# The down projection walks its column chunks backwards for the second half of the tokens

## The chip, the cores and the metric

The kernel runs on the 8 cores of one Trainium2 chip. Each core works on its own batch element and has its own copy of the weights in memory; the cores exchange nothing. The metric is the device time of the slowest core, in microseconds (us), as a median over runs.

## The reference

The input is x of shape (8, 2048, 2048); each core takes one 2048 x 2048 slice. The hidden size of the feed-forward block is 5632.

```
xn = layernorm(x)
s  = attn(layernorm(xn), W_in, W_out) + xn      # K and V rotated; A is a sum over tokens of cos_sim(K) * cos_sim(V)
g  = silu( qlinear( silu(qlinear(xn, wq_gate)) * qlinear(xn, wq_up), wq_down ) )
x  = x + s * g
qlinear(x, wq, scale): W = (wq - 128) * scale[:, None]; x @ W.T
```

The weights of the feed-forward block come as 32-bit integers from 0 to 255. What matters here is the last product: h (2048 tokens x 5632) times Wd (5632 x 2048), followed for each element by silu, a product with s and a sum with x.

## The kernel before

The program of each core has five stages, one after another on TensorE: K and V (L765, L775), Q with the token sum (L807, L789), the output projection of the attention (L836), gate and up (L854, L859), and the down projection (L870). Each engine has its own instruction list, written out in program order; they meet at semaphores. Transfers are issued by SP (SyncE) and by POOL (GpSimd). There is no scheduler.

**How the down projection is tiled.** A tile t (0 to 63) is 128 tokens by 512 output columns: 44 matmuls of 128x512, summed in one of eight PSUM buffers. Eight tiles in a row (q = t // 8, il = t % 8) use the same 512-column chunk of Wd. q 0 to 3 are the four chunks for the first 1024 tokens, q 4 to 7 are the same four chunks for the second 1024 tokens. I call the change from q=3 to q=4 the turn of halves; the second half starts with tile 32.

**What is in the buffers.** One chunk of Wd is 128 x 44 x 512 in bf16, 5632 KB, and there are two buffers for it, `wdB[0]` and `wdB[1]`, used in turn. POOL issues each chunk as four segments of 11 k-steps (`load_wd`, L434); the source is 32-bit, and the transfer converts it. VectorE (DVE) then takes 128 off each segment (`sub_wd`, L601) before TensorE may use it. The load for q waits until the last tile of q-2 is done (L451), and its `sub_wd` stands in DVE's list behind tiles 3 to 6 of q-1. The activations h stand in `hT[0]` and `hT[1]`, 512 tokens each, of the same size as a chunk of Wd. At first they hold the first half of the tokens; tiles with il 0 to 3 read `hT[0]`, those with il 4 to 7 read `hT[1]`. The second half was stored to the DRAM tensor `h_scr` in the stage before. It is brought into `hT[0]` and `hT[1]` at the turn, by SP (L335 to L340):

```
            if t in (29, 33):
                g = (t - 29) // 4
                e.wait_ge(t_d, 28 + 4 * g)
                for s in range(4):
                    e.dma_start(hT[g][:, s * SEG:(s + 1) * SEG, :],
```

Here `t_d` counts the tiles that TensorE has finished. TensorE waits for them ahead of tiles 32 and 36 (L888).

**What SP does for each tile.** In its loop over t (L328 to L343) SP first issues the two input loads of tile t+2, `s_f` (L316) and `x_f` (L317). They go into the buffers of tile t-1, so SP first waits until the store of tile t-1 has landed (L314). Then come, at t=29 and t=33, the four loads of `hT`, and then SP waits for DVE to finish tile t and issues its store to `out` (L342). So the loads of `hT[0]` are issued only behind the landing of tile 28's store, and those of `hT[1]` behind that of tile 32.

**Behind TensorE.** DVE multiplies the tile by the scale (L634), ScalarE applies silu (L732), DVE multiplies by s (L637), adds x (L639), and at il 3 to 6 does one `sub_wd`. TensorE may run up to seven tiles ahead of L634 (L889).

Of the kernel before, what the change touches and what calls it, by code (L numbers as in the profile page):

```python
# [17 lines left out]
NHT = HID // 128  # L18
# [4 lines left out]
CHUNKS = (2, 3, 0, 1)  # L23
PCOL = 2560
SEG = 11


def build_program():
# [128 lines left out]
    wdB = [wd0, wd1]  # L157
# [48 lines left out]
    def row(ap):  # L206
        return ap.rearrange("(o d) -> o d", o=1)

    def prog_sync(e):
# [94 lines left out]
        def load_sd(q):  # L304
            if q >= 2:
                e.wait_ge(v_fd, 8 * (q - 1))
            e.dma_start(sdB[q % 2], row(s_d[(q % 4) * 512:(q % 4 + 1) * 512])
                        .broadcast_to([128, 512])).then_inc(d_sd[q % 2], 16)

        def load_xs(t):  # L310
            hh, j, il = t // 32, (t // 8) % 4, t % 8
            gi = hh * 8 + il
            if t >= 3:
                e.wait_ge(d_o[t % 3], 16 * (t // 3))  # L314
                e.wait_ge(v_o, t - 2)
            e.dma_start(s_f[t % 3], s_scr[j, gi]).then_inc(d_sf[t % 3], 16)  # L316
            e.dma_start(x_f[t % 3], x_in[gi * 128:(gi + 1) * 128,  # L317
                                         j * 512:(j + 1) * 512]).then_inc(d_xf[t % 3], 16)
# [7 lines left out]
        for i in range(3):  # L326
            e.wait_ge(d_hs[i], 16 * (30 if i == 0 else 29))
        for t in range(64):  # L328
            hh, j, il = t // 32, (t // 8) % 4, t % 8
            gi = hh * 8 + il  # L330
            if il == 1 and t // 8 < 7:
                load_sd(t // 8 + 1)
            if t + 2 < 64:
                load_xs(t + 2)
# [5 lines that stand above are left out]
                                h_scr[g, :, s * SEG:(s + 1) * SEG, :]).then_inc(d_hT[g], 16)  # L340
            e.wait_ge(v_o, t + 1)
            e.dma_start(out[gi * 128:(gi + 1) * 128, j * 512:(j + 1) * 512],  # L342
                        s_f[t % 3]).then_inc(d_o[t % 3], 16)  # L343
# [3 lines left out]
    def prog_gpsimd(e):  # L347
        def scale_x2(il):
            e.wait_ge(d_x[il % 3], 16 * (il // 3 + 1))
            e.wait_ge(a_rr, il + 1)  # L350
            if il >= 2:
                e.wait_ge(t_tp, 2 * (il - 1))
            e.tensor_scalar(xn2b[il % 2], x_t[il % 3], nmA[:, il:il + 1], rrA[:, il:il + 1],
                            ALU.add, ALU.mult).then_inc(g_x2, 1)

        e.dma_start(idtb, ident_in).then_inc(d_id, 16)
        c0 = CHUNKS[0]
        for s in range(4):
            e.dma_start(wkB[0][:, 4 * s:4 * s + 4, :], wk4[c0, :, 4 * s:4 * s + 4, :]).then_inc(d_wk0[s], 16)
        scale_x2(0)  # L360
        for s in range(4):
            e.dma_start(wvB[0][:, 4 * s:4 * s + 4, :], wv4[c0, :, 4 * s:4 * s + 4, :]).then_inc(d_wv0[s], 16)
        for il in range(1, 4):
            scale_x2(il)

        def load_second(s):
            buf, src, q = (wkB, wk4, s) if s < 4 else (wvB, wv4, s - 4)
            e.dma_start(buf[1][:, 4 * q:4 * q + 4, :],
                        src[CHUNKS[1], :, 4 * q:4 * q + 4, :]).then_inc(d_w[1], 16)

        for il in range(NT):
            e.wait_ge(v_k, il + 1)
            e.wait_ge(v_v, il + 1)
            if il >= 3:
                e.wait_ge(d_ps[il % 3], ps_stored(il - 3))
            e.tensor_tensor(pst[il % 3][:, 0:512], kb[il % 2], vb[il % 2],
                            ALU.mult).then_inc(g_pq, 1)
            if il + 4 < NT:
                scale_x2(il + 4)
            if 2 <= il < 10:  # L380
                load_second(il - 2)
        for ci in (2, 3):
            e.wait_ge(t_v, 16 * (ci - 1))
            e.dma_start(wkB[ci % 2], wk4[CHUNKS[ci]]).then_inc(d_w[ci % 2], 16)
            e.dma_start(wvB[ci % 2], wv4[CHUNKS[ci]]).then_inc(d_w[ci % 2], 16)

        def load_wq(m):
            if m >= 3:
                e.wait_ge(t_q, (m - 2) * 4)
            e.dma_start(wqB[m % 3], wq4[m]).then_inc(d_wq[m % 3], 16)  # L390

        def load_wf(m):
            if m >= 2:
                e.wait_ge(t_u, (m - 1) * 4)
            e.dma_start(wgB[m % 2], wg4[m]).then_inc(d_wf[m % 2], 16)  # L395
            e.dma_start(wuB[m % 2], wu4[m]).then_inc(d_wf[m % 2], 16)

        def load_wo(j):
            if j >= 2:
                e.wait_ge(t_y, 16 * (j - 1))  # L400
            e.dma_start(woB[j % 2], wo4[j]).then_inc(d_wo[j % 2], 16)

        e.wait_ge(g_x2, NT)
        for m in range(3):
            load_wq(m)
        e.wait_ge(v_f, 32)
        e.wait_ge(a_vsq, 64)
        e.wait_ge(a_pq_s, 32)
        for i in (61, 62, 63):
            e.wait_ge(d_ps[i % 3], ps_stored(i))  # L410
        load_wo(0)
        for m in range(3, NKT):
            load_wq(m)
            if m == 6:
                load_wo(1)
            if m == 10:
                load_wf(0)
            if m == 12:
                load_wf(1)
        for t in range(64):  # L420
            if t in (16, 32):
                load_wo(t // 16 + 1)
            il = t % 16
            if t == 0:
                e.wait_ge(t_q, 60)
                for i in (1, 2):
                    e.wait_ge(d_wq[i], 16 * 5)
            e.wait_ge(d_xy[t % 3], 16 * (t // 3 + 1))
            if t >= 3:
                e.wait_ge(d_ss[t % 3], 16 * (t // 3))  # L430
            e.tensor_scalar(xs[t % 3], x_y[t % 3], nmA[:, il:il + 1], rstdA[:, il:il + 1],
                            ALU.add, ALU.mult).then_inc(g_xs, 1)

        def load_wd(q, s):  # L434
            e.dma_start(wdB[q % 2][:, s * SEG:(s + 1) * SEG, :],
                        wd4[q % 4, :, s * SEG:(s + 1) * SEG, :]).then_inc(d_wd[q % 2][s], 16)

        for m in range(2, NHT):
            load_wf(m)
            if m == 40:  # L440
                load_wd(0, 0)
                load_wd(0, 1)
        e.wait_ge(t_u, 176)
        e.wait_ge(v_h, 176)
        for i in range(3):
            e.wait_ge(d_hs[i], 16 * (30 if i == 0 else 29))
        load_wd(0, 2)
        load_wd(0, 3)
        for q in range(1, 8):
            if q >= 2:  # L450
                e.wait_ge(t_d, 8 * (q - 1))  # L451
            for s in range(4):
                load_wd(q, s)

    def prog_vector(e):
        count = [0]
# [141 lines left out]
                if t == 60:  # L598
                    sub_wf(0)

        def sub_wd(q, s):  # L601
            e.wait_ge(d_wd[q % 2][s], 16 * (q // 2 + 1))
            flat = wdB[q % 2][:, s * SEG:(s + 1) * SEG, :].rearrange("p k c -> p (k c)")
            e.tensor_scalar(flat, flat, -128.0, None, ALU.add).then_inc(v_wd, 1)

        for m in range(NHT):
# [20 lines left out]
        for t in range(64):  # L627
            q, il = t // 8, t % 8
            if il == 0:
                e.wait_ge(d_sd[q % 2], 16 * (q // 2 + 1))  # L630
            e.wait_ge(t_d, t + 1)
            if t >= 2:
                e.wait_ge(v_o, t - 1)
            e.tensor_tensor(fst[t % 2], ps[t % 8], sdB[q % 2], ALU.mult).then_inc(v_fd, 1)  # L634
            e.wait_ge(a_fd, t + 1)
            e.wait_ge(d_sf[t % 3], 16 * (t // 3 + 1))
            own(e.tensor_tensor(s_f[t % 3], s_f[t % 3], fst[t % 2], ALU.mult))  # L637
            e.wait_ge(d_xf[t % 3], 16 * (t // 3 + 1))
            e.tensor_tensor(s_f[t % 3], s_f[t % 3], x_f[t % 3], ALU.add).then_inc(v_o, 1)  # L639
            if 3 <= il < 7 and q < 7:  # L640
                sub_wd(q + 1, il - 3)

    def prog_scalar(e):
        count = [0]
# [89 lines left out]
    def prog_tensor(e):  # L734
# [129 lines left out]
        def down(t, segs):  # L864
            q, il = t // 8, t % 8
            for s in segs:
                if il == 0:
                    e.wait_ge(v_wd, q * 4 + s + 1)
                for k in range(s * SEG, (s + 1) * SEG):
                    ins = e.matmul(ps[t % 8], hT[il // 4][:, k, (il % 4) * 128:(il % 4 + 1) * 128],  # L870
                                   wdB[q % 2][:, k, :], start=(k == 0), stop=(k == NHT - 1))
            if segs[-1] == 3:
                ins.then_inc(t_d, 1)

# [104 lines left out]
```

## Time and profile before

| | |
|---|---|
| median of 3 runs | 2915.52 us (2911.16 to 2916.01) |
| the profiled execution, its own time | 2927.41 us |
| span of its slowest core (core 3) | 2925.6 us |
| spans of the eight cores | 2885.8 to 2925.6 us |
| TensorE busy, share of the span | 95% |
| VectorE, ScalarE, GpSimd | 26%, 14%, 6% |
| memory read, written | 354.56 MB, 55.58 MB |
| idle time of TensorE ahead of L870 | 55.9 us, of which 46.6 us until `hT` landed |

TensorE's busy time is the sum of modelled spans, so 95% doesn't mean that it works at its peak for 95% of the time; but where TensorE has work for it without a gap, tiles end at an even pace. An idle time in the profile has a releaser behind it: the event that ended it, which is not always what caused the delay.

### The profile page before, as it was taken

To read this page: it belongs to the slowest core of one execution; us is meant where nothing else is said; L and a number is where in the kernel's file an instruction comes from. 1 tells how busy PE (TensorE), PEld (TensorE's weight loads), DVE (VectorE), ACT (ScalarE), POOL (GpSimd) and SP (SyncE) were. 2 spreads that over 40 slices of the span, in tenths; PEclk is the share of its full clock that TensorE was granted. 3 is DMA by queue.
4 is the path that set the end of the run, shared out by engine and by line. 5 is a ranking of instruction groups with operands and counts; after the bars stand their busy time and mean duration, and the time that the engine had idled before them with its cause. 6 is when DMAs were issued, how large, how long until landed. Compare 5 with 4: busy or idle time off the path is not lost.

```text
span 2925.6 us, 33956 instructions; the slowest of 8 cores (2885.8 to 2925.6 us)
## 1 busy us (share of the span) xinstructions
PE 2786.9 (95%) x13136; PEld 1268.2 (43%) x13136; DVE 772.1 (26%) x1319; ACT 416.3 (14%) x852; POOL 188.3 (6%) x261
## 2 busy tenths in 40 slices
PE   5999899989988999999999999999999899948999
PEld 2544344434443444444444444444444344423444
DVE  4833566001244411111111111111111322302222
ACT  3622232211111101011010110101100000000000
POOL 2410000000111100000000000000000000000000
PEclk9999999999999999999999999999999999979999
DMA  7842622555255421221222222222333777785661
GB/s 185 198 83 43 128 68 66 107 123 112 72 150 146 141 47 38 52 54 39 53 49 44 53 43 48 55 39 52 59 74 61 170 167 169 161 211 172 160 159 65
DMA packets 110800, 286.49 MB, mean 98 GB/s; under 512 B 14257, under 2 KB 37937, under 8 KB 102449
## 3 DMA queue, kind: packets, MB, share of 16 engines
q0 software_dynamic: 23184, 125.87, 25.2%
q1 hardware_dynamic: 87458, 158.46, 17.5%
q8 instruction: 106, 1.74, 0.2%
q14 instruction: 52, 0.43, 0.1%
HBM read 354.56 MB, written 55.58 MB: 140 GB/s over the span
## 4 chain that ended last, share of the span: by engine, by line
PE 80%; DMA 17%; SPq 1%; DVE 1%; issue 1%; POOL 0%; ACT 0%; DVEq 0%; ACTq 0%; POOLq 0%
PE ps L859 21%; PE ps L854 21%; DMA out<-s_f 10%; PE ps L870 9%; PE ps L836 7%; PE ps L775 7%; PE ps L765 7%; PE ps L807 6%; DMA p_t<-p_scr 2%; DMA s_scr<-xs 1%; DMA wvB<-wv 1%; DMA rop<-rope 1%; DMA wdB<-wd 1%; SPq L317 1%; DMA hT<-h_scr 1%; PE ps L789 1%
## 5 line engine op out<-in xcount | busy, mean ns | idle before, releaser
L870 PE MATMUL ps<-wdB,hT 128*128 128x512 bf16 x2816 | 616.0, 382 | 55.9 <-DMA hT<-h_scr 46.6
L854 PE MATMUL ps<-xnT,wgB 128*128 128x512 bf16 x2816 | 636.5, 379 | 0.0
L859 PE MATMUL ps<-xnT,wuB 128*128 128x512 bf16 x2816 | 636.5, 379 | 0.0
L870 PEld LDWEIGHTS ps<-wdB,hT 128*128 128x128 bf16 x2816 | 277.0, 98 | 394.7 <-issue 67.8
L854 PEld LDWEIGHTS ps<-xnT,wgB 128*128 128x128 bf16 x2816 | 275.6, 98 | 332.2
L859 PEld LDWEIGHTS ps<-xnT,wuB 128*128 128x128 bf16 x2816 | 275.5, 98 | 332.3
L729 ACT ACTIVATE sig<-ps,cst_sb 128x512 f32<-128x512 f32 x176 | 120.9, 687 | 1098.5 <-PE ps L854 1098.5
L765 PE MATMUL ps<-wkB,xn2T 128*128 128x512 bf16 x1024 | 237.9, 386 | 19.7 <-DVE kb L496 8.4
L775 PE MATMUL ps<-wvB,xn2T 128*128 128x512 bf16 x1024 | 235.3, 383 | 8.5 <-DMA wvB<-wv 8.5
L836 PE MATMUL ps<-woB,qT 128*128 128x512 bf16 x1024 | 237.5, 386 | 2.3 <-DVE woB L563 1.4
L807 PE MATMUL ps<-xn2T,wqB 128*128 128x512 bf16 x1024 | 222.9, 379 | 0.0
L618 DVE SCALAR_TENSOR_TENSOR hT<-ps,cst_sb,sig 128x512 bf16<-128x512 f32 x88 | 66.1, 751 | 535.5 <-PE ps L859 535.5
L618 DVE SCALAR_TENSOR_TENSOR hst<-ps,cst_sb,sig 128x512 bf16<-128x512 f32 x88 | 66.1, 751 | 493.3 <-PE ps L859 493.3
L765 PEld LDWEIGHTS ps<-wkB,xn2T 128*128 128x128 bf16 x1024 | 100.3, 99 | 142.9 <-issue 29.2
L775 PEld LDWEIGHTS ps<-wvB,xn2T 128*128 128x128 bf16 x1024 | 100.4, 98 | 132.5 <-issue 13.6
L807 PEld LDWEIGHTS ps<-xn2T,wqB 128*128 128x128 bf16 x1024 | 99.7, 98 | 123.0 <-issue 4.4
L836 PEld LDWEIGHTS ps<-woB,qT 128*128 128x128 bf16 x1024 | 99.1, 99 | 113.1 <-issue 10.7
L732 ACT ACTIVATE fst<-fst 128x512 f32<-128x512 f32 x64 | 40.3, 630 | 635.6 <-DVE fst L634 635.6
L634 DVE TENSOR_TENSOR fst<-ps,sdB 128x512 f32<-128x512 f32 x64 | 44.1, 690 | 281.8 <-PE ps L870 281.8
L395 POOL DMA_DIRECT2D wgB<-wg x44 | 23.3, 529 | 1123.6 <-PE ps L859 1123.4
L592 DVE TENSOR_TENSOR xs<-xs,ps 128x512 f32<-128x512 f32 x64 | 44.0, 687 | 123.9 <-PE ps L836 123.7
L500 DVE TENSOR_TENSOR vb<-ps,bkB 128x512 f32<-128x512 f32 x64 | 44.2, 691 | 122.7 <-PE ps L775 122.7
(70 smaller groups left out, 1089.8 us busy)
## 6 DMA issues: line engine op xcount, KB each, us to landing
wdB<-wd POOLq DMA_DIRECT2D x32, 1408.0 KB, 26.8
wgB<-wg POOLq DMA_DIRECT2D x44, 512.0 KB, 5.8
wuB<-wu POOLq DMA_DIRECT2D x44, 512.0 KB, 7.9
x_t<-x SPq DMA_DIRECT2D x16, 1024.0 KB, 8.6
x_y<-x SPq DMA_DIRECT2D x64, 256.0 KB, 3.3
s_scr<-xs SPq DMA_DIRECT2D x64, 256.0 KB, 2.1
s_f<-s_scr SPq DMA_DIRECT2D x64, 256.0 KB, 3.1
x_f<-x SPq DMA_DIRECT2D x64, 256.0 KB, 3.8
```

The lines of the kernel that those rows point to most:

```text
L500: e.tensor_tensor(v_, ps[(2 * t + 1) % 4], bias[:, 1, :], ALU.add).then_inc(v_v, 1)
L592: e.tensor_tensor(xs[t % 3], xs[t % 3], ps[t % 4], ALU.add).then_inc(v_s, 1)
L618: e.scalar_tensor_tensor(dst, ps[(2 * g + 1) % 8], suP[:, m:m + 1], sig[g % 2], ALU.mult, ALU.mult).then_inc(v_h, 1)
L634: e.tensor_tensor(fst[t % 2], ps[t % 8], sdB[q % 2], ALU.mult).then_inc(v_fd, 1)
L729: e.activation(sig[g % 2], ps[(2 * g) % 8], AF.Silu, scale=sgP[:, m:m + 1]).then_inc(a_g, 1)
L765: ins = e.matmul(ps[(2 * t) % 4], xn2T[:, k, il * 128:(il + 1) * 128], wkB[slot][:, k, :], start=(k == 0), stop=(k == NKT - 1))
L775: ins = e.matmul(ps[(2 * t + 1) % 4], xn2T[:, k, il * 128:(il + 1) * 128], wvB[slot][:, k, :], start=(k == 0), stop=(k == NKT - 1))
L807: ins = e.matmul(ps[g % 3], wqB[m % 3][:, k, :], xn2T[:, k, n * 512:(n + 1) * 512], start=(k == 0), stop=(k == NKT - 1))
L836: ins = e.matmul(ps[t % 4], qT[:, k, il * 128:(il + 1) * 128], woB[j % 2][:, k, :], start=(k == 0), stop=(k == NKT - 1))
L854: ins = e.matmul(ps[(2 * g) % 8], wgB[m % 2][:, k, :], xnT[:, k, n * 512:(n + 1) * 512], start=(k == 0), stop=(k == NKT - 1))
L859: ins = e.matmul(ps[(2 * g + 1) % 8], wuB[m % 2][:, k, :], xnT[:, k, n * 512:(n + 1) * 512], start=(k == 0), stop=(k == NKT - 1))
L870: ins = e.matmul(ps[t % 8], hT[il // 4][:, k, (il % 4) * 128:(il % 4 + 1) * 128], wdB[q % 2][:, k, :], start=(k == 0), stop=(k == NHT - 1))
```

## The change

For the second half of the tokens the chunks are taken in the order 3, 2, 1, 0. At the turn of halves chunk 3 is in `wdB[1]` and chunk 2 in `wdB[0]`, so q=4 and q=5 use them as they stand, without loading them again. Chunks 1 and 0 are then loaded for q=6 and q=7. There are six chunk loads (n = 0 to 5) in place of eight. Three tables give the chunk of a q (`J_OF`), the load that a q uses (`LOAD_OF`) and the buffer of a load (`SLOT_OF`).

- POOL: `load_wd` runs over n. The loads n=4 and n=5 wait for 40 and 48 finished tiles.
- DVE: `sub_wd` stands behind tiles 3 to 6 of q = 0, 1, 2 (for q+1) and of q = 5, 6 (for the loads 4 and 5). In q = 3 and 4 there is none.
- SP: the order and the waits are the same; only the columns of `s_d`, `s_scr`, x and `out` follow the new chunk.
- TensorE: the same 2816 matmuls in the same order of tokens; the buffer of Wd differs in q 4 to 7.

```diff
+J_OF = (0, 1, 2, 3, 3, 2, 1, 0)
+LOAD_OF = (0, 1, 2, 3, 3, 2, 4, 5)
+SLOT_OF = (0, 1, 0, 1, 1, 0)
...
         def load_xs(t):
-            hh, j, il = t // 32, (t // 8) % 4, t % 8
+            hh, j, il = t // 32, J_OF[t // 8], t % 8
...
-        def load_wd(q, s):
-            e.dma_start(wdB[q % 2][:, s * SEG:(s + 1) * SEG, :],
-                        wd4[q % 4, :, s * SEG:(s + 1) * SEG, :]).then_inc(d_wd[q % 2][s], 16)
+        def load_wd(n, s):
+            j, slot = (0, 1, 2, 3, 1, 0)[n], SLOT_OF[n]
+            e.dma_start(wdB[slot][:, s * SEG:(s + 1) * SEG, :],
+                        wd4[j, :, s * SEG:(s + 1) * SEG, :]).then_inc(d_wd[slot][s], 16)
...
-        for q in range(1, 8):
-            if q >= 2:
-                e.wait_ge(t_d, 8 * (q - 1))
+        for n in range(1, 6):
+            if n >= 2:
+                e.wait_ge(t_d, (8, 16, 40, 48)[n - 2])
             for s in range(4):
-                load_wd(q, s)
+                load_wd(n, s)
...
-            if 3 <= il < 7 and q < 7:
+            if 3 <= il < 7 and q in (0, 1, 2):
                 sub_wd(q + 1, il - 3)
+            if 3 <= il < 7 and q in (5, 6):
+                sub_wd(q - 1, il - 3)
...
                 if il == 0:
-                    e.wait_ge(v_wd, q * 4 + s + 1)
+                    e.wait_ge(v_wd, LOAD_OF[q] * 4 + s + 1)
                 for k in range(s * SEG, (s + 1) * SEG):
                     ins = e.matmul(ps[t % 8], hT[il // 4][:, k, (il % 4) * 128:(il % 4 + 1) * 128],
-                                   wdB[q % 2][:, k, :], start=(k == 0), stop=(k == NHT - 1))
+                                   wdB[SLOT_OF[LOAD_OF[q]]][:, k, :], start=(k == 0), stop=(k == NHT - 1))
```

POOL's list of the kernel before, from the load for q=2 to that for q=7 (`wdB0_115` is buffer 0, `wdB1_123` buffer 1; each pair of rows is one chunk):

```order
L435 DMA wdB0_115<-wd4 128x5632 [waits t_d]
L435 DMA wdB0_115<-wd4 128x5632 x3
L435 DMA wdB1_123<-wd4 128x5632 [waits t_d]
L435 DMA wdB1_123<-wd4 128x5632 x3
L435 DMA wdB0_115<-wd4 128x5632 [waits t_d]
L435 DMA wdB0_115<-wd4 128x5632 x3
L435 DMA wdB1_123<-wd4 128x5632 [waits t_d]
L435 DMA wdB1_123<-wd4 128x5632 x3
L435 DMA wdB0_115<-wd4 128x5632 [waits t_d]
L435 DMA wdB0_115<-wd4 128x5632 x3
L435 DMA wdB1_123<-wd4 128x5632 [waits t_d]
L435 DMA wdB1_123<-wd4 128x5632 x3
```

The same place of POOL's list with the change:

```order
L439 DMA wdB0_115<-wd4 128x5632 [waits t_d]
L439 DMA wdB0_115<-wd4 128x5632 x3
L439 DMA wdB1_123<-wd4 128x5632 [waits t_d]
L439 DMA wdB1_123<-wd4 128x5632 x3
L439 DMA wdB1_123<-wd4 128x5632 [waits t_d]
L439 DMA wdB1_123<-wd4 128x5632 x3
L439 DMA wdB0_115<-wd4 128x5632 [waits t_d]
L439 DMA wdB0_115<-wd4 128x5632 x3
```

The third and the fourth load of the first list (released by tiles 24 and 32) are gone, and the last two have changed buffers.

DVE's list of the kernel before, in q=3, from tile 27 to tile 28:

```order
L634 TENSOR_TENSOR fst1_117<-ps3,sdB1_125 128x512 [waits t_d,v_o]
L637 TENSOR_TENSOR s_f0_129<-s_f0_129,fst1_117 128x512 [waits a_fd,d_sf0]
L639 TENSOR_TENSOR s_f0_129<-s_f0_129,x_f0_126 128x512 [waits v_self,d_xf0]
L604 TENSOR_SCALAR wdB0_115<-wdB0_115 128x5632 [waits d_wd0_0]
L634 TENSOR_TENSOR fst0_116<-ps4,sdB1_125 128x512 [waits t_d,v_o]
```

The same place with the change:

```order
L639 TENSOR_TENSOR fst1_117<-ps3,sdB1_125 128x512 [waits t_d,v_o]
L642 TENSOR_TENSOR s_f0_129<-s_f0_129,fst1_117 128x512 [waits a_fd,d_sf0]
L644 TENSOR_TENSOR s_f0_129<-s_f0_129,x_f0_126 128x512 [waits v_self,d_xf0]
L639 TENSOR_TENSOR fst0_116<-ps4,sdB1_125 128x512 [waits t_d,v_o]
L642 TENSOR_TENSOR s_f1_130<-s_f1_130,fst0_116 128x512 [waits a_fd,d_sf1]
```

The row that waits for a segment of Wd is gone here, and in the same way behind three further tiles of q=3 and four tiles of q=4.

## Rows read from the trace of the kernel before

**Rows 1.** The page, part 2: the span in 40 slices.
```profile
PEclk9999999999999999999999999999999999979999
```

**Rows 2.** The page, part 5: the down projection's matmuls.
```profile
L870 PE MATMUL ps<-wdB,hT 128*128 128x512 bf16 x2816 | 616.0, 382 | 55.9 <-DMA hT<-h_scr 46.6
```

**Rows 3.** Timeline of TensorE, core 3, down projection: start, us, what [idle before].
```profile
2278.87 285.50 PE L870 MATMUL ps<-wdB,hT 128*128 128x512 bf16 x1309 [7.54 <-DVE wdB L604]
2601.91 39.88 PE L870 MATMUL ps<-wdB,hT 128*128 128x512 bf16 x176 [37.54 <-DMA hT<-h_scr]
2650.82 268.94 PE L870 MATMUL ps<-wdB,hT 128*128 128x512 bf16 x1232 [9.02 <-DMA hT<-h_scr]
```

**Rows 4.** Timeline of all queues, core 3, half-turn, in order of time.
```profile
2488.95 2.12 POOL L435 DMA_DIRECT2D wdB<-wd  x4 [73.85 <-PE ps L870]
...
2494.89 0.38 SPq L342 DMA_DIRECT2D out<-s_f  x1
...
2527.74 0.32 SPq L316 DMA_DIRECT2D s_f<-s_scr  x1
...
2558.01 3.28 SPq L339 DMA_DIRECT2D hT<-h_scr  x4
...
2561.38 0.53 SPq L342 DMA_DIRECT2D out<-s_f  x1
2564.55 0.69 DVE L634 TENSOR_TENSOR fst<-ps,sdB 128x512 f32<-128x512 f32 x1 [4.81 <-PE ps L870]
2564.92 2.12 POOL L435 DMA_DIRECT2D wdB<-wd  x4 [73.85 <-PE ps L870]
...
2609.07 0.32 SPq L316 DMA_DIRECT2D s_f<-s_scr  x1
...
2630.19 2.67 SPq L339 DMA_DIRECT2D hT<-h_scr  x4
```

**Rows 5.** Timeline, core 3, one undisturbed tile of the second half.
```profile
2663.52 0.69 DVE L634 TENSOR_TENSOR fst<-ps,sdB 128x512 f32<-128x512 f32 x1 [16.87 <-PE ps L870]
...
2666.74 0.34 SPq L342 DMA_DIRECT2D out<-s_f  x1
...
2670.40 0.42 SPq L317 DMA_DIRECT2D x_f<-x  x1
```

**Rows 6.** Windows, core 3: stretch, length, busy (instructions) of five engines, PEclk, DMA.
```profile
2651.00:2661.00 10.00, 10.00 (x34) 3.85 (x33) 0.00 (x0) 0.00 (x0) 0.00 (x0) 0.72 0.48 158
...
2671.00:2746.00 75.00, 75.00 (x349) 34.02 (x348) 22.76 (x28) 5.04 (x8) 2.12 (x4) 1.00 0.66 162
```

**Rows 7.** A core's span, with its mean granted clock.
```profile
core 1: 2904.5 us, clock 0.986
```

**Rows 8.** Timelines of core 0 (first row) and core 1, half-turn.
```profile
2611.36 268.63 PE L870 MATMUL ps<-wdB,hT 128*128 128x512 bf16 x1207 [31.35 <-DMA hT<-h_scr]
...
2543.82 3.80 SPq L339 DMA_DIRECT2D hT<-h_scr  x4
...
2570.11 39.65 PE L870 MATMUL ps<-wdB,hT 128*128 128x512 bf16 x176 [10.73 <-DMA hT<-h_scr]
...
2612.74 1.79 SPq L339 DMA_DIRECT2D hT<-h_scr  x4
...
2630.75 267.96 PE L870 MATMUL ps<-wdB,hT 128*128 128x512 bf16 x1232 [21.00 <-DMA hT<-h_scr]
```

**Rows 9.** DMA issues from 2050 us on, core 3: count, KB each, median landing.
```profile
wdB<-wd POOLq DMA_DIRECT2D x32, 1408.0 KB, 26.8
...
out<-s_f SPq DMA_DIRECT2D x64, 256.0 KB, 3.7
hT<-h_scr SPq DMA_DIRECT2D x8, 1408.0 KB, 16.1
```

**Rows 10.** Tile wdB, core 3: its 32 loads' landing times.
```profile
DMA to landing us min/median/max: 12.3/26.8/59.7
```

More of the change, by code:

```diff
@@ L306, in load_sd @@
                 e.wait_ge(v_fd, 8 * (q - 1))
-            e.dma_start(sdB[q % 2], row(s_d[(q % 4) * 512:(q % 4 + 1) * 512])
+            e.dma_start(sdB[q % 2], row(s_d[J_OF[q] * 512:(J_OF[q] + 1) * 512])
                         .broadcast_to([128, 512])).then_inc(d_sd[q % 2], 16)
         def load_xs(t):
-            hh, j, il = t // 32, (t // 8) % 4, t % 8
+            hh, j, il = t // 32, J_OF[t // 8], t % 8
             gi = hh * 8 + il
@@ L328, in prog_sync @@
         for t in range(64):
-            hh, j, il = t // 32, (t // 8) % 4, t % 8
+            hh, j, il = t // 32, J_OF[t // 8], t % 8
             gi = hh * 8 + il
@@ L599, in prog_vector, with sub_wd @@
                     sub_wf(0)
-        def sub_wd(q, s):
-            e.wait_ge(d_wd[q % 2][s], 16 * (q // 2 + 1))
-            flat = wdB[q % 2][:, s * SEG:(s + 1) * SEG, :].rearrange("p k c -> p (k c)")
+        def sub_wd(n, s):
+            slot = SLOT_OF[n]
+            e.wait_ge(d_wd[slot][s], 16 * (1, 1, 2, 2, 3, 3)[n])
+            flat = wdB[slot][:, s * SEG:(s + 1) * SEG, :].rearrange("p k c -> p (k c)")
             e.tensor_scalar(flat, flat, -128.0, None, ALU.add).then_inc(v_wd, 1)
```

## The prediction

> **What bounds the kernel now.** I first read the groups of instructions by line for TensorE. Most lines have next to no idle time; the down projection waits 55.9 us, 46.6 of them until `hT` landed [rows 2]. The timeline of TensorE says where. On core 3, the slowest, it stops twice at the turn of halves: 37.54 us ahead of tile 32 and 9.02 us ahead of tile 36 [rows 3]. Nothing else in this stage stops it after 2278.87 us, so the turn is the only place where the change can win much.
>
> Next I ask why `hT` is late, and read the timeline of all queues around the turn [rows 4]. The pace comes from POOL: it is released by tiles 24 and 32 at 2488.95 and 2564.92, so a tile takes 75.97 / 8 = 9.496 us. Tile 28 should therefore be done 3 x 9.496 = 28.5 us ahead of tile 31's L634 at 2564.55, at 2536.1. Two things happen.
> - At 2488.95 POOL issues the Wd chunk for q=4. The store that SP issues at 2494.89 lands behind it: SP goes on at 2527.74, 32.9 us later, where such a store takes 3.7 us in the median [rows 9]. SP is then some tiles behind, and issues `hT[0]` at 2558.01 only.
> - At 2564.92 POOL issues the Wd chunk for q=5, and the two transfers share the DMA engines. TensorE starts again at 2601.91, 43.9 us after the issue of `hT[0]`. Where no Wd load runs beside it, the same amount takes 20.6 us (`hT[1]`, 2630.19 to 2650.82, on core 3) or 18.0 us (core 1, 2612.74 to 2630.75) [rows 3, 4, 8].
> SP's next store, issued at 2561.38, holds it until 2609.07, and so `hT[1]` is late as well. Core 0 shows that it is the same cause at another time: there the second wait is the long one, 31.35 us [rows 8].
>
> **The change part by part.**
>
> *The Wd loads for q=4 and q=5 go.* These are 8 of 32 transfers of 1408 KB [rows 9], and exactly the two chunks named above. With them both causes of the delay go. I work out the new times on core 3.
> - With no Wd load in q=3, SP is in step with the tiles. One undisturbed tile shows the cycle: L634 at 2663.52, the store's issue at 2666.74, and the last input load behind its landing ends at 2670.40 + 0.42 [rows 5]. So SP is free for `hT` about 7.4 us after a tile's L634. Tile 28 at 2536.1 gives the issue of `hT[0]` at 2543.5.
> - It lands 18.0 to 20.6 us later, at 2561.5 to 2564.1. TensorE ends tile 31 at 2278.87 + 285.50 = 2564.4 [rows 3]. The wait is 0, with a margin of 0.3 to 2.9 us. That is thin, and the first place where I may be wrong.
> - `hT[1]` has the same allowance: SP may issue it 7.4 us after tile 32, and TensorE needs it 28.5 us after it, less the 0.2 us by which L634 follows the matmuls. Again 20.9 us against 18.0 to 20.6.
> So both waits go: 37.54 + 9.02 = 46.6 us.
>
> *The clock.* After each wait TensorE starts below full speed. The granted clock is 0.72 in the 10 us after the second wait, so part of them at the 1.2 GHz level, and 1.00 in the 75 us from 2671 on, which is 2.4 GHz [rows 6]; the page's slice there shows 7 among the nines [rows 1]. The price is read from the pieces [rows 3]: 4 tiles took 39.88 us where 4 x 9.496 = 38.0, and 28 tiles took 268.94 where 28 x 9.496 = 265.9. That is 1.9 + 3.0 = 4.9 us, which goes with the waits.
>
> *The waits for Wd at tiles 32 and 40 go,* and the 8 `sub_wd` with them. DVE has 26% of the span to do, and TensorE didn't stop for it there. Nothing.
>
> *The loads n=4 and n=5* are released by 40 and 48 tiles and used from tiles 48 and 56 on, as the loads for q=6 and q=7 were. Each has 8 x 9.496 = 76 us; the longest segment of any Wd load took 59.7 us [rows 10]. Cost 0, with 16 us to spare even then. The stores held up behind them remain in q = 1, 2, 5 and 6; TensorE may run seven tiles, 66 us, ahead of DVE, and a store held up for 32.9 us doesn't use that up.
>
> *The column order* of `s_f`, `x_f`, `out` and the scale changes addresses only, with the same sizes and counts. Nothing.
>
> *The sum.* 46.6 + 4.9 = 51.5 us on core 3, which comes to 2925.6 - 51.5 = 2874.1. Is another core the slowest then? Core 1 has waits of 10.73 and 21.00, and its pieces of 39.65 and 267.96 us hold 1.7 + 2.1 us of slow clock [rows 8]; its span of 2904.5 [rows 7] becomes 2904.5 - 35.5 = 2869.0. So core 3 stays the slowest. The profiled execution took 2927.4 us, and would take 2927.4 - 51.5 = 2875.9.
>
> *From there to the median.* The median of the runs shown is 2915.5, 11.9 us less. There are two readings. If the profile's surplus lies elsewhere, the median falls by the whole sum, to 2864.0. If the surplus is the wait itself, then an unprofiled run has a shorter wait and less to win: core 1's waits are 46.6 - 31.7 = 14.9 us shorter than core 3's, which is about the surplus. Then the median ends at 2875.9. The rows don't decide; I take the middle, 2870.
>
> **A rule that speaks against it.** The margin rests on 18.0 to 20.6 us for 5632 KB, 320 to 280 GB/s. The Trainium skill (HBM Reference, Specifications) says that the two cores of a pair share one memory's bandwidth: alone a core measures about 425 GB/s, with both streaming each gets about 358. With the change all cores load `hT` at the same point of their program, and pairs coincide more. By that ratio, as an estimate, 20.6 us could become 24.5, and each load would be 3.6 us late, for a time of about 2882; but the share of 358 itself is above the rate of both rows and would give 16.1 us, with no wait. No row here shows two paired cores in it at once.
>
> **The rivals.**
> - *`hT[1]` is late, `hT[0]` isn't.* SP's store of tile 29 stands behind `hT[0]` in its queue, so SP resumes at about 2564.6. In the trace it took 2630.19 - 2609.07 = 21.1 us from there to the issue of `hT[1]` [rows 4]. That gives 2585.7, landing at 2606.3; TensorE needs it at 2564.4 + 38.0 = 2602.4. A wait of 3.9 us and 3.0 of slow clock: 2877. Against it: those 21.1 us hold stores of 5 to 6 us each beside a Wd load's tail, where the median is 3.7.
> - *The loads of the eight cores slow one another.* The nearest row is core 1's `hT[0]`, 2543.82 to 2570.11, 26.3 us [rows 8]. Then each load is 5.4 us late, 10.8 in all, and the 4.9 us of clock stay: 2870 + 15.7 = 2886. The rule above is beside this one.
> - *Slower.* The same mechanism, at its far end: the eight cores' `hT` loads, now at one time, land as slowly as the longest Wd segment, 59.7 us. Each wait is then 59.7 - 20.9 = 38.8, 77.6 in all against 46.6: 31 us slower, 2946. It decides from 20.9 + 46.6 / 2 = 44.2 us a load. Against it: 43.9 us is what a load took with a whole Wd chunk beside it, and that chunk is gone.
> - *It does nothing.* SP is late for another reason than the Wd loads, and the waits stay: 2915.5. Against it: the store that held SP for 32.9 us was issued 6 us behind a Wd load [rows 4].
>
> **How the numbers follow.** The forecast (both waits gone or under 2 us) has 0.70, the late `hT[1]` 0.14, cores that slow one another 0.10, slower 0.03, no effect 0.03. The range holds the first two and their unknowns. Below: 2864.0, less some 6 us for what the runs and a better start of the second half may add. Above: 2886, the third case's value. So 2857 to 2886. About 0.2%, 6 us, is what a measurement can tell from no change. The first three cases are faster: 0.94. No effect is 0.02 within it and 0.01 slower by some small cost that I haven't found; with the slower case that makes 0.04.
>
> **What would show it.** Right: no wait of TensorE on `hT` over 2 us, the clock at 1.00 through the turn, `hT[0]` issued some 7.4 us after tile 28's L634 and landed within 21, 24 loads of Wd, and stores of 3 to 5 us through q=3 outside the `hT` loads. Wrong: `hT[0]` issued late without a Wd load ahead of it, `hT` loads of over 21 us, or a new wait of TensorE for `sub_wd` at tile 48 or 56.

## The result, and the profile after

The changed kernel takes 2875.1 us in the median on record, against 2914.8 us for the kernel before in the same series; the ratio is 0.986 (95% interval 0.985 to 0.988). A second series on another occasion gave 0.984 (0.979 to 0.989). The change makes the kernel 40 us faster. (On this chip an execution is now and then disturbed, with one die at a lower granted clock: one such execution stands in the median on record, which is 2874.3 us without it, and all times below leave such executions out, so that some kernels have a single one.)

The profiled execution took 2876.5 us, with a span of 2875.0 us on its slowest core, now core 6 (2923.1 us before; core 3, the slowest before, has 2869.2 us). From the page of the changed kernel, the granted clock in 40 slices, the down projection's matmuls, and the loads of Wd:

```profile
PEclk9999999999999999999999999999999999999999
...
L877 PE MATMUL ps<-wdB,hT 128*128 128x512 bf16 x2759 | 609.5, 381 | 14.3 <-DVE wdB L609 8.2
...
wdB<-wd POOLq DMA_DIRECT2D x24, 1408.0 KB, 28.4
```

The slice that stood at 7 [rows 1] is a 9. The idle time ahead of the down projection's matmuls is 14.3 us in place of 55.9 [rows 2], and its main releaser is no longer `hT` but the wait for the first Wd chunk at the start. There are 24 Wd loads, where there were 32.

TensorE's timeline in the down projection, on core 6 (start, length, what, and in brackets the idle time ahead of it):

```profile
2279.28 282.82 PE L877 MATMUL ps<-wdB,hT 128*128 128x512 bf16 x1279 [0.22 <-issue]
2562.58 38.15 PE L877 MATMUL ps<-wdB,hT 128*128 128x512 bf16 x173 [0.48 <-DMA hT<-h_scr]
2603.09 266.07 PE L877 MATMUL ps<-wdB,hT 128*128 128x512 bf16 x1207 [2.36 <-DMA hT<-h_scr]
```

These answer to [rows 3]: the waits of 37.54 and 9.02 us are now 0.48 and 2.36. The four tiles between them take 38.15 us, the 28 behind them 266.07, where it was 39.88 and 268.94 on core 3: the slow clock behind the waits is gone too. The other seven cores show no wait on `hT` at all in their timelines. The queues on core 6 (DVE's L639 of tile 28, then SP):

```profile
2533.78 0.69 DVE L639 TENSOR_TENSOR fst<-ps,sdB 128x512 f32<-128x512 f32 x1 [6.36 <-PE ps L877]
...
2537.00 0.34 SPq L345 DMA_DIRECT2D out<-s_f  x1
...
2540.76 3.14 SPq L342 DMA_DIRECT2D hT<-h_scr  x4
...
2579.96 4.03 SPq L342 DMA_DIRECT2D hT<-h_scr  x4
```

SP now issues `hT[0]` 7.0 us after tile 28's first work on DVE, at 2533.78, and `hT[1]` 7.5 us after that of tile 32. Before, `hT[0]` went out at 2558.01 on core 3, 22 us after the time worked out for tile 28 [rows 4].

### The profile page after: what moved, and what is told of

Its sections match the earlier page's. It is cut to its first block, busy times and chain, and to the rows that moved or that the text cites. A ratio compares the mean times of both kernels' runs of the same rounds, so it can differ in the third digit from the quotient of the medians.

```text
span 2875.0 us, 33668 instructions; the slowest of 8 cores (2850.8 to 2875.0 us)
## 1 busy us (share of the span) xinstructions
PE 2767.4 (96%) x12874; PEld 1266.9 (44%) x13136; DVE 759.4 (26%) x1311; ACT 416.5 (14%) x852; POOL 184.6 (6%) x253
## 4 chain that ended last, share of the span: by engine, by line
PE 90%; DMA 8%; issue 1%; DVE 1%; SPq 0%; POOL 0%; ACT 0%; DVEq 0%; ACTq 0%; POOLq 0%
PE ps L866 21%; PE ps L861 21%; PE ps L877 18%; PE ps L843 7%; PE ps L782 7%; PE ps L772 7%; PE ps L814 7%; DMA p_t<-p_scr 1%; DMA hT<-h_scr 1%; DMA s_scr<-xs 1%; DMA wvB<-wv 1%; DMA rop<-rope 1%; DMA wdB<-wd 1%; PE ps L796 1%; PE ps L826 0%
## 5 line engine op out<-in xcount | busy, mean ns | idle before, releaser
L877 PE MATMUL ps<-wdB,hT 128*128 128x512 bf16 x2759 | 609.5, 381 | 14.3 <-DVE wdB L609 8.2
L772 PE MATMUL ps<-wkB,xn2T 128*128 128x512 bf16 x1003 | 236.3, 386 | 20.6 <-DMA wkB<-wk 8.1
L639 DVE TENSOR_TENSOR fst<-ps,sdB 128x512 f32<-128x512 f32 x64 | 44.2, 690 | 268.2 <-PE ps L877 268.2
```

The costliest lines, as they stand in the source:

```text
L772: ins = e.matmul(ps[(2 * t) % 4], xn2T[:, k, il * 128:(il + 1) * 128], wkB[slot][:, k, :], start=(k == 0), stop=(k == NKT - 1))
```

## The experiments

**Which of the two missing loads is worth what.** Four kernels, each compared with the kernel before on one chip, where that took 2922.8 us in the median of four runs (2917.2 to 2944.7).

*The other order alone.* `J_OF` as in the change, but the chunks of q=4 to 7 are each loaded anew, at their old times:

```diff
-                        wd4[q % 4, :, s * SEG:(s + 1) * SEG, :]).then_inc(d_wd[q % 2][s], 16)
+                        wd4[J_OF[q], :, s * SEG:(s + 1) * SEG, :]).then_inc(d_wd[q % 2][s], 16)
```

> The second half takes the chunks as 3, 2, 1, 0, but each of them is loaded anew at its old time: eight chunk loads, as before. Theory (the gain is the two missing loads at tiles 24 and 32): nothing is won, about 2915 us, waits of TensorE on hT of 30 to 47 us in all. Rival (the other order of addresses and chunks is itself worth something): about 2875 us.

Measured: 2914.8 us (one run). Core 2, its slowest, has the two waits again:

```profile
2583.02 41.03 PE L871 MATMUL ps<-wdB,hT 128*128 128x512 bf16 x176 [24.27 <-DMA hT<-h_scr]
2638.49 268.53 PE L871 MATMUL ps<-wdB,hT 128*128 128x512 bf16 x1232 [14.44 <-DMA hT<-h_scr]
```

They sum to 38.7 us, and on the eight cores to 30 to 39 us. So the order of the columns alone takes away no wait. The one time lies 2.5 us under the fastest run of the kernel before in this series and inside what that took in the others (2910.5 to 2933.3): a gain of the size of the change's is excluded, one of a few us is not.

*Only chunk 3 is kept.* q=5 loads chunk 2 anew when tile 31 is done:

```diff
-LOAD_OF = (0, 1, 2, 3, 3, 2, 4, 5)
-SLOT_OF = (0, 1, 0, 1, 1, 0)
+LOAD_OF = (0, 1, 2, 3, 3, 4, 5, 6)
+SLOT_OF = (0, 1, 0, 1, 0, 1, 0)
...
-            j, slot = (0, 1, 2, 3, 1, 0)[n], SLOT_OF[n]
+            j, slot = (0, 1, 2, 3, 2, 1, 0)[n], SLOT_OF[n]
...
-                e.wait_ge(t_d, (8, 16, 40, 48)[n - 2])
+                e.wait_ge(t_d, (8, 16, 32, 40, 48)[n - 2])
```

> Chunk 3 is kept for q=4, chunk 2 is loaded anew at tile 32 for q=5; seven chunk loads. Theory (a Wd load ahead of or beside a load of hT is what makes it late): hT[0] is on time, with a wait under 3 us; the load at tile 32 holds SP's stores, so hT[1] is late by some 31 us, as on core 0 of the kernel before, and with 2 to 3 us of slow clock the time is about 2907 us. Rival (the gain is spread over the loads that go, a share for each): half of 39.6 us is left, about 2895 us.

Measured: 2910.7 us (one run). POOL, SP, DVE and TensorE on core 4, the slowest:

```profile
2561.78 2.12 POOL L439 DMA_DIRECT2D wdB<-wd  x4 [149.82 <-PE ps L877]
...
2563.82 1.24 SPq L345 DMA_DIRECT2D out<-s_f  x1
2597.58 0.32 SPq L319 DMA_DIRECT2D s_f<-s_scr  x1
...
2615.74 1.89 SPq L342 DMA_DIRECT2D hT<-h_scr  x4
...
2620.91 1.62 DVE L609 TENSOR_SCALAR wdB<-wdB 128x5632 bf16<-128x5632 bf16 x1
2634.20 268.69 PE L877 MATMUL ps<-wdB,hT 128*128 128x512 bf16 x1232 [34.98 <-DMA hT<-h_scr]
```

`hT[0]` is on time (no wait over 1.5 us on any core). The Wd load at 2561.78 holds SP's store of 2563.82, which lands only ahead of 2597.58, 33.8 us later. `hT[1]` goes out at 2615.74, and TensorE waits 34.98 us; on the eight cores it is 28.6 to 35.0. The load itself needs only 2634.20 - 2615.74 = 18.5 us. So here the wait is made by SP being held, and not by `hT`'s own transfer being slowed. With a chunk load its four `sub_wd` come back too, but the first of them runs at 2620.91, behind the issue of `hT[1]`, so they have no part in this wait.

*Only chunk 3 is kept, and it is used for q=5.* The order of the second half is 2, 3, 1, 0, and chunk 2 is loaded anew when tile 23 is done:

```diff
-J_OF = (0, 1, 2, 3, 3, 2, 1, 0)
-LOAD_OF = (0, 1, 2, 3, 3, 2, 4, 5)
-SLOT_OF = (0, 1, 0, 1, 1, 0)
+J_OF = (0, 1, 2, 3, 2, 3, 1, 0)
+LOAD_OF = (0, 1, 2, 3, 4, 3, 5, 6)
+SLOT_OF = (0, 1, 0, 1, 0, 0, 1)
...
-                e.wait_ge(t_d, (8, 16, 40, 48)[n - 2])
+                e.wait_ge(t_d, (8, 16, 24, 40, 48)[n - 2])
```

> The second half takes the chunks as 2, 3, 1, 0: chunk 2 is loaded anew at tile 24 for q=4, chunk 3 is kept for q=5; seven chunk loads. Theory: SP's store is held for about 33 us, hT[0] is issued some 14 us late (as before, 2558 against 2543.5) but lands within 21 us, because nothing runs beside it: a wait of 10 to 15 us, then one of 0 to 4 us, with 2 to 5 us of slow clock: 2888 to 2899 us. Rival (what counts is the load that runs beside hT, SP's lateness costs nothing): no wait, 2875 us. Rival (a share for each load): 2895 us, but with the waits spread over both.

Measured: 2887.3 us (2884.5 to 2890.8). On core 4, the slowest:

```profile
2485.87 2.12 POOL L439 DMA_DIRECT2D wdB<-wd  x4 [73.85 <-PE ps L877]
...
2490.79 0.46 SPq L345 DMA_DIRECT2D out<-s_f  x1
...
2521.60 0.32 SPq L319 DMA_DIRECT2D s_f<-s_scr  x1
...
2553.07 2.02 SPq L342 DMA_DIRECT2D hT<-h_scr  x4
...
2572.94 306.74 PE L877 MATMUL ps<-wdB,hT 128*128 128x512 bf16 x1408 [11.63 <-DMA hT<-h_scr]
```

The store of 2490.79 holds SP for 30.8 us in the same way, but there are five tiles left for SP to catch up in, and one wait of 2.9 to 11.6 us is what remains (I had expected 10 to 15, and a time from 2888 us on). On the other seven cores the first store behind this load holds SP only 11.9 to 21.9 us. Without a Wd load beside it the `hT` load takes 19.9 us. So the load at tile 24 costs some 10 to 13 us against the changed kernel, the one at tile 32 some 33 to 36, and the two together in the kernel before 40: they overlap. My reading is that a late `hT[0]` stops TensorE and so gives SP time to catch up for `hT[1]`; the kernel before fits it (37.54 and 9.02 us on core 3, 0.36 and 31.35 on core 0), but no run separates it.

*The kernel before, with `hT` off SP's queue.* ScalarE issues its loads behind tiles 27 and 31, so no store stands ahead of them; the eight Wd loads stay:

```diff
-            if t in (29, 33):
-                g = (t - 29) // 4
...
             e.activation(fst[t % 2], fst[t % 2], AF.Silu).then_inc(a_fd, 1)
...
+            if t in (27, 31):
+                g = (t - 27) // 4
+                e.wait_ge(t_d, 28 + 4 * g)
+                for s in range(4):
+                    e.dma_start(hT[g][:, s * SEG:(s + 1) * SEG, :],
+                                h_scr[g, :, s * SEG:(s + 1) * SEG, :]).then_inc(d_hT[g], 16)
```

> The kernel before with all eight chunk loads, but the loads of hT are issued by ScalarE behind its work on tiles 27 and 31, so they stand behind no store. If SP's lateness is the cause and the Wd load beside hT is harmless: no wait on hT, about 2870 to 2875 us. If both count (theory): hT[0] goes out at about 2533 on core 3 and takes up to 44 us beside the Wd loads, a wait of 0 to 13 us, and hT[1] is in time: 2875 to 2890 us. If only the Wd load beside it counts: still 30 us or more, over 2905 us.

Measured: 2892.6 us (one run), 2.6 over my range, and the waits are not where I put them. On core 4:

```profile
2547.10 2.12 POOL L429 DMA_DIRECT2D wdB<-wd  x4 [73.86 <-PE ps L873]
2547.59 1.78 ACTq L734 DMA_DIRECT2D hT<-h_scr  x4
...
2605.57 4.81 PE L873 MATMUL ps<-wdB,hT 128*128 128x512 bf16 x11 [21.03 <-DMA hT<-h_scr]
```

No core waits for `hT[0]`; all wait 18 to 21 us for `hT[1]`. On this core it is issued half a microsecond behind a whole Wd chunk and takes 58.0 us (2547.59 to 2605.57), where it takes 18 to 21 alone. So the Wd load delays `hT` in both ways: it holds the queue ahead of it, and it slows the load that runs beside it. Moving `hT` to another queue won some 30 us here, by a single run; with the Wd loads gone as well (below), nothing is left of the waits.

**What is left, and how thin the margin is.** Four kernels on one chip, where the kernel before took 2919.5 us. First the changed kernel itself.

> The changed kernel itself, as a measure on the same chip for the three that follow: 2873 to 2877 us.

Measured: 2877.5 us (2872.9 to 2878.0). Core 3 was the slowest and waited 0.41 and 1.19 us for `hT`, the others not at all.

*The changed kernel with `hT` issued by ScalarE,* with the same edit as in the last kernel of the group above:

> The changed kernel with the loads of hT issued by ScalarE behind tiles 27 and 31, some 8 us earlier than by SP. Theory (the margin of hT is thin where two paired cores load at once, 21.8 and 23.1 us on core 6): no wait on hT on any core, and stores are no longer held behind hT; the slowest core wins its 2.8 us: 2871 to 2874 us. Rival (with the Wd loads gone the issue time doesn't matter): no difference, 2873 to 2877 us, waits as in the changed kernel.

Measured: 2875.1 us (one run). No core waits for `hT`, but the time can't be told from the changed kernel's: what the slowest core had to win was under 3 us.

*A start over eight tiles.* At the start of the down projection the third segment of the first Wd chunk isn't there yet. The kernel does the first two segments for four tiles and then waits; here it does them for eight:

```diff
-                if t < 4:
-                    e.wait_ge(v_h, 173 + t // 2)
-                    down(t, (0, 1))
-                    if t == 3:
-                        for u in range(4):
-                            down(u, (2, 3))
-                else:
-                    e.wait_ge(v_h, 173 + t // 2)
-                    down(t, (0, 1, 2, 3))
+                e.wait_ge(v_h, 173 + t // 2)
+                down(t, (0, 1))
+                if t == 7:
+                    for u in range(8):
+                        down(u, (2, 3))
```

> The changed kernel, and at the start of the down projection the first two segments of k-steps are done for eight tiles before the last two segments, in place of four. That is 38 us of work before the third segment of Wd is wanted, in place of 19. Theory (what is left to win is the wait for the first chunk): on core 6 of the changed kernel, tiles 0 to 31 took 316.7 us where 32 x 9.496 = 303.9, so up to 12.8 us go; no wait on wdB, about 2863 us. Rival (eight tiles that finish within 38 us pile up before DVE and SP, and the first sub_wd of the next chunk is late): a new wait on wdB at tile 8 of 3 us or more, 2867 to 2875 us.

Measured: 2894.6 us (2890.3 to 2903.3), slower than the changed kernel by 17 to 20 us. The rival's place was right, its price far too small. Core 5 at tile 8:

```profile
2320.14 3.20 POOL L439 DMA_DIRECT2D wdB<-wd  x4 [66.84 <-PE ps L877]
...
2321.60 1.62 DVE L609 TENSOR_SCALAR wdB<-wdB 128x5632 bf16<-128x5632 bf16 x1
2321.78 0.32 SPq L319 DMA_DIRECT2D s_f<-s_scr  x1
...
2337.47 0.69 DVE L642 TENSOR_TENSOR s_f<-s_f,fst 128x512 f32<-128x512 f32 x1 [13.66 <-DMA s_f<-s_scr]
2348.20 0.69 DVE L644 TENSOR_TENSOR s_f<-s_f,x_f 128x512 f32<-128x512 f32 x1 [10.03 <-DMA x_f<-x]
2348.81 1.62 DVE L609 TENSOR_SCALAR wdB<-wdB 128x5632 bf16<-128x5632 bf16 x1
...
2350.57 1.86 PE L877 MATMUL ps<-wdB,hT 128*128 128x512 bf16 x4 [23.85 <-DVE wdB L609]
```

The wait at the start is all but gone (0.85 us at most on any core). But the eight tiles end within about 38 us of one another, DVE and SP fall behind, and the inputs of tile 6 are issued 1.6 us behind the next Wd load. They are held as the stores were, and with them DVE, and behind DVE the last `sub_wd` that TensorE needs. Two cores of eight weren't hit, and had spans of 2845.3 and 2848.4 us; on the other six the wait at tile 8 is 20 to 25 us.

*The same over six tiles:*

> The same with six tiles, 28.5 us of work. On core 6 of the changed kernel the third segment was ready 23.5 us and the fourth 32.3 us after the start; the fourth is wanted at 30.9 us, so a wait of 1 to 2 us stays: about 2865 us. If the pile-up of the rival above is real, this one is the faster of the two.

Measured: 2897.9 us (2892.8 to 2899.5), no better: waits of 16 to 33 us at tile 8 on six cores. I had expected 2865 us, or this kernel to be the faster of the two if the pile-up was real; the pile-up is real and it is not, and no run here shows why.

The last four kernels ran in two further series, where the kernel before took 2923.3 us (the next two) and 2920.3 us (the last two).

*The start over eight tiles, and `sub_wd` two tiles earlier in q=0.* This takes what is urgent out from behind the tile that is late:

```diff
+            if 1 <= il < 5 and q == 0:
+                sub_wd(1, il - 1)
-            if 3 <= il < 7 and q in (0, 1, 2):
+            if 3 <= il < 7 and q in (1, 2):
                 sub_wd(q + 1, il - 3)
```

> The start with eight tiles, and in q=0 the four sub_wd of the next chunk stand behind tiles 1 to 4 in DVE's list, in place of tiles 3 to 6. In the run with eight tiles the last of them stood behind tile 6, whose inputs were issued 2 us behind the Wd load for q=2 and landed 15 to 26 us later; that made the wait of 24 us at tile 8. Theory (this order alone was the loss): no wait on wdB over 1 us, no wait on hT over 3 us, 2861 to 2867 us, some 10 us below the changed kernel. Rival (the stores that pile up delay the sub_wd in any place, or delay hT): 2875 us or more.

Measured: 2862.1, 2882.2, 2885.8 and 2886.4 us. In the profiled run (2886.4) no core waits at the start or at tile 8, but core 5 waits at tile 16:

```profile
2398.47 3.31 POOL L439 DMA_DIRECT2D wdB<-wd  x4 [72.86 <-PE ps L879]
2399.49 1.62 DVE L609 TENSOR_SCALAR wdB<-wdB 128x5632 bf16<-128x5632 bf16 x1
2399.71 0.32 SPq L319 DMA_DIRECT2D s_f<-s_scr  x1
...
2426.38 1.62 DVE L609 TENSOR_SCALAR wdB<-wdB 128x5632 bf16<-128x5632 bf16 x1
2428.15 12.11 PE L879 MATMUL ps<-wdB,hT 128*128 128x512 bf16 x46 [23.10 <-DVE wdB L609]
```

It is the same race, one chunk later: the inputs of the tile that stands ahead of the last `sub_wd` are issued 1.2 us behind the next Wd load. The other seven spans are 2847 to 2860 us. In two of the other three runs, too, one core's span stands 20 us or more above the rest; in the third none does, and that is the 2862.1.

The same with `hT` issued by ScalarE:

> The same with the loads of hT issued by ScalarE. Theory: where two paired cores load hT in the same 5 us it takes 22 to 26 us, so SP's margin of 21 is used up; ScalarE issues 8 us or more earlier. No wait on hT on any core, 0 to 4 us below the run with eight tiles and early sub_wd: 2858 to 2865 us. Rival: no difference to that run.

Measured: 2888.9 us (2884.6 to 2892.8). The wait at tile 16 (26 us on core 7) covers what `hT` could show, so this run doesn't decide on it; the expected 2858 to 2865 us missed.

*The start over eight tiles, and `sub_wd` two tiles earlier in q=0, 1 and 2:*

```diff
-            if 3 <= il < 7 and q in (0, 1, 2):
-                sub_wd(q + 1, il - 3)
+            if 1 <= il < 5 and q in (0, 1, 2):
+                sub_wd(q + 1, il - 1)
```

> As the run with eight tiles and early sub_wd, with the four sub_wd behind tiles 1 to 4 in q=0, 1 and 2. There the wait had moved to tile 16 on one core of eight: the last sub_wd stood at tile 14 and ran at 2426.38, behind inputs held by the Wd load issued at 2398.47; the one two tiles ahead of it ran at 2394.15. Theory: with all four two tiles earlier they run before the next Wd load goes out, no wait on wdB over 3 us on any core, 2860 to 2867 us in every run. Rival (the wait moves on to another place, such as hT or tile 24): still 2880 us or more in most runs.

Measured: 2867.5 us (2864.4 to 2867.9), a ratio of 0.981 (0.980 to 0.983) to the kernel before. No core waits for Wd, and none for `hT` over 1.6 us. The slowest core, core 2, from the start of the down projection to its end:

```profile
2250.80 342.70 PE L877 MATMUL ps<-wdB,hT 128*128 128x512 bf16 x1552
2594.25 266.06 PE L877 MATMUL ps<-wdB,hT 128*128 128x512 bf16 x1207 [0.76 <-DMA hT<-h_scr]
```

And this one with `hT` issued by ScalarE:

> The same with the loads of hT issued by ScalarE: no wait on hT at all. Theory: 0 to 4 us below the run with SP's loads, 2858 to 2865 us. Rival: no difference between the two.

Measured: 2865.5 us (2861.8 to 2866.9), a ratio of 0.981 (0.980 to 0.983). Core 0:

```profile
2246.50 607.95 PE L880 MATMUL ps<-wdB,hT 128*128 128x512 bf16 x2816
```

All eight cores have the down projection in one piece of 607.95 us, which is 64 tiles at 9.5 us. The 2 us between the last two kernels lie within their spread. Both beat the changed kernel by 7 to 12 us (2874.3 and 2877.5 in its two series, on other occasions than this one).

## Why the prediction was right, and where it was off

- **The place and the mechanism.** The prediction put the gain at the turn of halves, in two waits made by the Wd loads released by tiles 24 and 32. That is shown: the order alone gives 2914.8, either load put back brings back its own wait (2910.7 and 2887.3), and both gone leave 0.48 and 2.36 us. The second is over the 2 us that the forecast allowed.
- **The sum.** 51.5 us were worked out for the profiled execution, 2927.4 to 2875.9 us. Measured: 2876.5. On core 3, for which the sum was made, the down projection took 671.9 us before and 620.7 after, 51.2 less, the 4.9 us of slow clock among them. That the whole execution agrees so closely is in part luck: core 3 should have stayed the slowest, at 2874.1, but also began its down projection 5.1 us earlier and ended at 2869.2, while core 6, which the prediction didn't look at, stood at 2923.1 before and is the slowest now.
- **From the profiled execution to the median: the step that was off.** I took the middle of two readings, 2870, where the second one, 2875.9, comes within 1 us of the measured 2875.1. The kernel before had a long wait on its slowest core in its profiled execution (46.6 us), and a usual run has less: 38.7 us on the slowest core where the order alone was changed, with the same eight loads and 2914.8 us. The changed kernel has no such wait to vary, and its profiled execution lies 1 to 2 us from its median, not 12. The trace of the kernel before shows what set its slowest cores apart. The store that held SP for 32.9 us behind the load at tile 24 [rows 4] is the case of cores 3 and 6 alone; on the other six the first store behind that load held SP for 12.8 to 14.9 us, as on core 1:

```profile
2483.95 2.12 POOL L435 DMA_DIRECT2D wdB<-wd  x4 [73.86 <-PE ps L870]
...
2486.80 0.34 SPq L342 DMA_DIRECT2D out<-s_f  x1
...
2501.32 0.32 SPq L316 DMA_DIRECT2D s_f<-s_scr  x1
```

Cores 3 and 6 are the two slowest, with first waits of 37.5 and 37.2 us against 0.4 to 12.2 on the others. Where the order alone was changed, one core had such a store (32.4 us, the others 11.7 to 17.9), and it is again the slowest. With so few executions that is no proof, but all of it fits the second reading: the profile's surplus was the wait itself, and the prediction, by taking the slowest core's 46.6 us for the gain, overstated it by about 11 us.
- **SP's step.** I worked out 7.4 us from a tile's work on DVE to the issue of `hT`; it was 7.0.
- **The margin.** I took 18.0 to 20.6 us for an `hT` load against an allowance of 20.9. On core 6 it took 21.8 and 23.1 us. Loads of over 21 us were one of the prediction's own signs of being wrong, so this term was sized too low at its upper end, and the two small waits, 2.8 us in all, are what it costs. Of the rivals, the one of a late `hT[1]` didn't occur: it had SP issue `hT[1]` late, and SP issued it 7.5 us after tile 32, in step. What was long is the load itself, as in the rival of cores that slow one another, at 2.8 us and not the 15.7 priced. That price came from a row that isn't one of two cores alone: core 1's `hT[0]`, 26.3 us from 2543.82 on, had its own Wd load beside it, issued at 2559.92. The last section has the rows for it.
- **The loads n=4 and n=5** cost nothing: no core waits for Wd after the start. The slower case did not occur.

## What to carry to other kernels

A large transfer hurts not only by its bytes but by the small ones issued just behind it: look in the timeline for the first store or input behind each large load, and ask which engine waits in order behind it, and what urgent work stands behind that engine. If a wait depends on a race between queues, it differs from core to core and from run to run, and one profiled execution's slowest core can overstate what its removal is worth. Before spreading or moving such work, see whether the transfer is needed at all: what is still in the buffer costs nothing if the loop comes back to it first.

## What the runs showed of the hardware

**A load beside a converting one.** 256 KB stores of SP, 3.7 us in the median [rows 9], held SP for 30.8 to 33.8 us in the rows shown when issued 2 to 6 us behind a Wd chunk from POOL. It is not always so: core 1's store above, 2.9 us behind the chunk, held it for 14.5 us, and on most cores of these traces the holds behind a chunk are mostly either 12 to 16 us or some 28 to 36. The 5632 KB of `hT`, 18 to 21 us alone, took 43.9 us on core 3 before [rows 3, 4] and 58.0 us when issued together with a whole chunk. The Trainium skill (DMA: Bandwidth & Descriptors, Queues, rings and completion order) says that each DMA engine takes turns between its queues, a packet at a time. The slowing of `hT` agrees with it in kind; the nine-fold time of the small stores is more than I had expected from taking turns, and no run here shows why it is that long, nor why it is one or the other.

**Two neighbouring cores at once.** I take, for `hT`, the time from SP's issue to SP's next input load, which waits for the store behind it. In six traces without a Wd load beside `hT` (the changed kernel's two, six and eight tiles at the start, and the two with early `sub_wd` and SP's loads), I compare each core with its neighbour in the pair (0 and 1, 2 and 3, and so on), and count the nearer of the neighbour's two `hT` loads. Where the two were issued 0.4 to 5.5 us apart, a load took 21.1 to 25.7 us; at more than 12.0 us apart, 18.5 to 20.9; from 8 to 12 us apart, 19.1 to 22.5. Cores outside the pair don't count: in the changed kernel's profile core 5 issued 1.4 us ahead of core 6 and took 18.5 us. The rates say the same. This is the middle of the load of `hT[0]` on core 5, alone in its pair, and on core 6, with core 7 beside it (stretch, length, busy time of five engines, then granted clock, DMA share, GB/s):

```profile
2543.34:2553.34 10.00, 10.00 (x48) 4.56 (x47) 2.08 (x3) 1.13 (x2) 0.00 (x0) 1.00 1.01 421
2544.76:2554.76 10.00, 9.95 (x47) 4.51 (x47) 2.47 (x4) 0.63 (x1) 0.00 (x0) 1.00 1.00 340
```

In the same 10 us of their loads, cores 0 to 5 moved 413 to 432 GB/s, core 6 340 and core 7 387. The Trainium skill (HBM Reference, Specifications) says that the two cores of a pair share a memory's bandwidth, about 425 GB/s for one core alone and about 358 for each with both streaming; these rows agree with it. The estimate ahead of the result by the ratio of those figures, 24.5 us, lies among the 21.1 to 25.7. That the share of 358 lies above the mean rate of the rows, and would therefore cost nothing, did not hold: in its middle a load alone in its pair moves more than that. It remains a comparison of cores as they happened to fall, and no run set the distance on purpose.
